# Row maxima by one transpose to eight partitions and a DMA to their row, with the zero fill of the results spread over the turns

**Trace summary.** The page is one execution under the profiler, slowest core; times in us unless marked ns, Lnnn a source line. Parts: engine busy times, 40 slices in busy tenths (PEclk is TensorE's granted clock), DMA queues, the critical chain, the costliest instruction groups (busy, mean ns, idle before and its releaser), DMA issues. The chain is left out here.

```text
span 2878.7 us, 54059 instructions
## 1 busy us (share of the span) xinstructions
PE 2457.9 (85%) x16096; PEld 2068.2 (72%) x16096; DVE 2072.6 (72%) x4198; ACT 1098.9 (38%) x1600; POOL 1409.4 (49%) x1257
## 2 busy tenths in 40 slices
PE   3769732978877999999999999999958999999945
PEld 1212211656656999999999999999957888888944
DVE  4899975999985666767666667667625777777843
ACT  3655452346642333333333333333313333333412
POOL 1775511656652455544545554445444666566620
PEclk9989855999997999999999999999979999999965
DMA  8452945012117000000000000000003222222259
GB/s 193 121 129 79 249 93 115 0 51 66 58 61 237 10 17 17 17 17 17 15 12 16 17 17 17 15 13 11 11 10 94 71 71 78 74 62 69 76 190 291
DMA packets 201330, 199.63 MB, mean 69 GB/s; under 512 B 21214, under 2 KB 173788, under 8 KB 200192
## 3 DMA queue, kind: packets, MB, share of 16 engines
q1 hardware_dynamic: 172032, 133.12, 17.5%
q10 hardware_dynamic: 10752, 33.04, 3.8%
q0 software_dynamic: 18432, 32.34, 3.4%
HBM read 100.58 MB, written 96.99 MB: 69 GB/s over the span
## 5 line engine op out<-in xcount | busy, mean ns | idle before, releaser
L1965 POOL DMA_INDIRECT slots_x<-xg,sslot x256 | 253.5, 990 | 500.5 <-DVE sslot L1717 363.5
L1122 PE MATMUL ps<-va,pt 128*128 128x129 f32 x4096 | 498.0, 274 | 0.0
L833 ACT ACTIVATE pt<-ps 128x512 f32<-128x512 f32 x512 | 299.6, 597 | 485.8 <-PE ps L921 471.5
L1122 PEld LDWEIGHTS ps<-va,pt 128*128 128x128 f32 x4096 | 480.7, 191 | 3.5
L1989 POOL DMA_INDIRECT y_tok<-ye,ids x320 | 321.6, 1005 | 239.0 <-DVE ye L1780 144.6
L1660 DVE TENSOR_REDUCE nmax<-ps 128x1 f32<-128x1024 f32 x256 | 305.5, 1214 | 12.1 <-PE ps L1133 11.8
L1232 PE MATMUL ps<-w_sb,hm 128*128 128x128 f32 x2560 | 302.8, 277 | 0.0
L919 PE MATMUL ps<-qt,xt 128*128 128x256 f32 x1024 | 295.8, 289 | 1.5 <-DVE qt L1725 1.4
L1232 PEld LDWEIGHTS ps<-w_sb,hm 128*128 128x128 f32 x2560 | 296.4, 194 | 0.1
L921 PE MATMUL ps<-qt,xt 128*128 128x256 f32 x1024 | 288.6, 282 | 0.0
L920 PE MATMUL ps<-qt,xt 128*128 128x256 f32 x1024 | 288.5, 282 | 0.0
(11 more groups left out here) (307 smaller groups left out, 5534.3 us busy)
## 6 DMA issues: line engine op xcount, KB each, us to landing
slots_x<-p SPq DMA_DIRECT2D x80, 288.0 KB, 4.1
xe<-slots_x SPq DMA_DIRECT2D x80, 288.0 KB, 3.0
xin<-in_x SPq DMA_DIRECT2D x32, 512.0 KB, 3.3
y_tok<-zeros SPq DMA_DIRECT2D x64, 256.0 KB, 3.2
hm<-y_tok SPq DMA_DIRECT2D x32, 512.0 KB, 5.2
out<-ot ACTq DMA_DIRECT2D x32, 512.0 KB, 3.9
xc<-in_x SPq DMA_DIRECT2D x48, 256.0 KB, 5.6
res<-xc SPq DMA_DIRECT2D x32, 256.0 KB, 6.7
```

What stands on the lines that cost most here:

```text
L833: nc.scalar.activation(pt[:, qq % 2, 2 * kp:2 * kp + 2, :], ps[:, 4 + kp % 2, :].rearrange("p (k n) -> p k n", k=2), ACT.Exp).then_inc(exp ...
L1122: ins = mm(ps[:, 6 + q % 2, 0:C + 1], pt[:, q // 2 % 2, k, q % 2 * P:(q % 2 + 1) * P], va[:, k, :], start=(k == 0), stop=(k == TILES - 1))
L1965: g.indirect_dma_start(slots_x, bass.IndirectOffsetOnAxis(sslot[:, k:k + 1], 0), xg[:, k, :], None, bounds_check=SLOTS - 1, oob_is_err=Fal ...
```

**Old kernel.**

| | us |
|---|---|
| median of 3 runs | 2839.05 |
| lowest, highest | 2837.38, 2889.61 |
| span of the profiled execution | 2878.7 |
| TensorE (matmul) busy in the whole span | 2457.9 |
| VectorE busy in the whole span | 2072.6 |
| stretch 890 to 930 us: TensorE busy, granted clock, DMA | 36.73, 0.87, 274 GB/s |
| stretch 930 to 970 us: TensorE busy, granted clock, DMA | 40.00, 1.00, 1 GB/s |
| stretch 1500 to 1540 us: TensorE busy, granted clock, DMA | 40.00, 1.00, 15 GB/s |
| stretch 1500 to 1540 us: VectorE busy, ScalarE, GpSimd | 27.77, 13.29, 19.70 |

**Computes.**

```python
x = _L0_conv_ref(x, ...)
t = _to_tokens(x)                      # (32, 1024, 128)
t = t + _L1_attn_ref(_ln_t(t), W_k, W_q, W_v)
t = t + _L1_ffn_ref(_ln_t(t), ...)

def _L1_attn_ref(x, W_k, W_q, W_v):
    K = jnp.einsum('btd,dk->btk', x, W_k)
    Q = jnp.einsum('btd,dq->btq', x, W_q)
    V = jnp.einsum('btd,dv->btv', x, W_v)
    scores = jnp.einsum('bqd,bkd->bqk', Q, K)
    attn = jax.nn.softmax(scores, axis=2)
    return jnp.einsum('bta,bav->btv', attn, V)

def _L1_ffn_ref(h, ...):
    ...
    y_tok = ybuf[idx, pos_g] * (prb * kept)[:, None]   # a token over capacity has a zero row
```

**Change tried.** The eight one-column transposes become one transpose of the 128 x 8 tile `nmax` to eight partitions of PSUM, and it moves ahead of the token transposes. VectorE copies these 8 x 128 values to a new tile `nrow`, and a DMA from SyncE's queue writes them as one row of 1024 into `qt`; TensorE waits for that DMA. The loop of 64 zero fills is gone; each of the 32 query turns issues two of them behind its row DMA.

```diff
--- before.py
+++ after.py
@@ -340,6 +340,7 @@
         amat = as_("amat", [P, 2, C], F32R)
         wv = as_("wv", [P, 2, C], F32R)
         nmax = as_("nmax", [P, TILES])
+        nrow = as_("nrow", [TILES, P], F32R)
         ones = as_("ones", [P, P])
         gw = as_("gw_sb", [P, E])
         gb = as_("gb_sb", [P, TILES * E])
@@ -400,6 +401,7 @@
         ln1_ready, xn_ready = sem("ln1_ready"), sem("xn_ready")
         ln2_ready, xg_ready = sem("ln2_ready"), sem("xg_ready")
         xh_ready, xl_ready, qh_ready, ql_ready, nm_ready = (sem(n) for n in ("xh_ready", "xl_ready", "qh_ready", "ql_ready", "nm_ready"))
+        nrow_ready = sem("nrow_ready")
         st_full, exp_done = sem("st_full"), sem("exp_done")
         av_full, av_free = sem("av_full"), sem("av_free")
         lg_ready, ex_ready, oh_ready = sem("lg_ready"), sem("ex_ready"), sem("oh_ready")
@@ -598,9 +600,16 @@
 
             sp.wait_ge(zeros_set, 1)
             y_rows = y_tok.rearrange("(n k p) c -> n p k c", k=4, p=P)
-            with sp.Fori(0, B * HW // N512) as i:
-                sp.dma_start(y_rows[bass.ds(i, 1), :, :, :].rearrange("n p k c -> p (n k) c"),
-                             zeros[:, :].rearrange("p (k c) -> p k c", c=C)).then_inc(y_zero, 16)
+
+            def turn(t):
+                if t.query:
+                    sp.wait_ge(nrow_ready, t.b + 2)
+                    sp.dma_start(f32(qt[0:1, 1 - t.par, 0, :]).rearrange("o (k n) -> o k n", k=TILES), f32(nrow[:, :])).then_inc(nm_ready, 16)
+                    for k in range(2):
+                        sp.dma_start(y_rows[bass.ds((t.b + 1) * 2 + k, 1), :, :, :].rearrange("n p k c -> p (n k) c"),
+                                     zeros[:, :].rearrange("p (k c) -> p k c", c=C)).then_inc(y_zero, 16)
+
+            all_turns(sp, turn)
             sp.wait_ge(y_zero, 16 * CHUNKS)
 
             sp.wait_ge(scat_st, B * TILES * 16)
@@ -1136,7 +1145,7 @@
 
                 if t.back:
                     pe.wait_ge(ql_ready, b + 1)
-                    pe.wait_ge(nm_ready, b + 1)
+                    pe.wait_ge(nm_ready, b * 16 + 16)
                 scores(0, 0)
                 if t.back:
                     t.free(pe, "values")
@@ -1192,15 +1201,13 @@
                 maximum(6)
                 maximum(7)
                 attend(6)
+                if t.query:
+                    t.free(pe, "negmax")
+                    pe.wait_ge(b_free, t.b_["max6"] + 1)
+                    nc.tensor.transpose(t.at("negmax")[0:TILES, 0:P], nmax[:, :], ident).then_inc(a_full, 1)
                 if t.tokens:
                     pe.wait_ge(xn_ready, b + 3)
                     transposes("xT", lambda k: xn[:, k * P:(k + 1) * P])
-                if t.query:
-                    t.free(pe, "negmax")
-                    pe.wait_ge(b_free, t.b_["max6"] + 1)
-                    for j in range(TILES):
-                        ins = nc.tensor.transpose(t.at("negmax")[0:1, j * P:(j + 1) * P], nmax[:, j:j + 1], ident)
-                    ins.then_inc(a_full, 1)
                 attend(7)
 
             all_turns(pe, turn)
@@ -1722,8 +1729,9 @@
                 update(6)
                 if t.query:
                     t.full(dve, "negmax")
-                    v.tensor_copy(qt[0:1, nxt, 0, :], t.at("negmax")[0:1, :]).then_inc(nm_ready, 1)
-                    dve.wait_ge(nm_ready, b + 2)
+                    wait_at_least(dve, nm_ready, b * 16 + 16)
+                    v.tensor_copy(nrow[:, :], t.at("negmax")[0:TILES, 0:P]).then_inc(nrow_ready, 1)
+                    dve.wait_ge(nrow_ready, b + 2)
                     dve.sem_inc(a_free, 1)
                 if t.tokens:
                     dve.wait_ge(xh_ready, b + 3)
```

**Outcome.** The kernel now needs 2.2% more time.

The changed kernel took 2898.07 us (median of 4 executions, 2893.31 to 2899.88). The kernel before took 2839.05, 2837.38, 2889.61 and 2884.07 us in the same comparison. The ratio formed against its short executions is 1.0216, 95% interval 1.0193 to 1.0239. The profile shown before is of a 252 us execution (span 2878.7), and the two shortest executions of the kernel before are, by their times, of the other kind.

What follows compares the result with a forecast made beforehand. TensorE was taken to bound the query turns; a 0.95 us later scores start, including 0.24 us of load delay, gave 29 us over 31 turns, with 1 or 2 us perhaps returned by the burst's end: 2867 us, range 2843 to 2893.

Steps and rivals of the forecast that it cites:

- the turns' cost: End of the query turns: scores start later in the 31 turns followed by scores, 29 us in all.
- the delay of a turn: End of each query turn: the row arrives about 1515.3 against a scores start at 1514.34, 0.95 us later.
- The start of VectorE's copy of the maxima: End of a turn: copy could begin at 1512.86, where the cast began, following update 6, and end at 1513.1.
- The row of maxima: Row DMA between VectorE and scores: about 1.9 us to land plus some 0.1 us semaphore hop each way, arriving about 1515.3.
- TensorE bounds the turns: Stage of about 38.6 us per turn: TensorE busy 40.00 of 40 us, so any delay there counts in full.
- The delay of TensorE's own loads: End of a turn: TensorE waits about 0.94 us for the maximum; loads end near 1514.66 instead of 1514.42, 0.24 us later.
- VectorE's saved microsecond: Most of VectorE's 1.21 us one-partition cast removed: worth nothing, as VectorE idles a quarter of the time.
- The spread zero fill: Zeros of 512 KB a turn issued behind the row: nothing waits for them; the burst's end may return 1 or 2 us.

**Why the prediction was wrong.**

Forecast were 2867 us, 1.0% above 2839, within 2843 to 2893. Measured were 2898 us and a ratio of 1.0216 (1.0193 to 1.0239).

**The main cause of the measured 2.2% is not the change.** It is a loop of the convolution stage, in lines that the change doesn't touch, that takes 199 or 252 us from one execution to the next. The executions of the kernel before that the ratio was formed with (2837 and 2839 us) have the short loop by their times, and all four executions of the changed kernel beside them were at the long one's times. With both kernels at the long loop the changed one took 2893.56 us against 2882.09, a ratio of 1.0036 (1.0022 to 1.0050), and the medians over all executions with the long loop are 9.8 us apart. So some 10 of the 59 us between 2839 and 2898 go to the change.

**What makes the loop long or short** is how many of VectorE's casts and subtractions in it start while one of GpSimd's subtractions runs. Alone a cast takes 0.42 us and a subtraction 0.69; caught in this way they take up to 2.65 and 2.93. In the long loop 57 of 115 operations are caught, in the short one 29 of 114. A single added wait, which lets GpSimd's first subtraction of an image start only behind both casts for the next one, left 28 of 116 caught and took the kernel before from 2882.09 to 2842.39 us, with no long execution left. Both lengths came in the kernel before, in the same kernel with the zero fill alone spread (2832 and 2893 us), in the changed kernel with its transpose put back behind the token transposes (2848 and 2901) and, by its time, in the changed kernel itself (2841 once in 15 executions; 5 of 36 for the kernel before). What picks the length in an execution was not found.

**The step that failed first: the sum stood on the wrong base.** It added the turns' cost, read in a profile with a span of 2878.7 us, to a median of 2839.05 us that the profile's execution was not one of. On the base that the profile belongs to, the same 29 us give about 2910 us; on the median they give 2867. The spread of 2837 to 2890 us was in the table, and was not traced to a stage. This alone put the forecast some 45 us too low (2884 for the median with the long loop, against 2839), and the next step hid part of it by an error the other way (31 turns of 0.53 us too much are 16 us), so the forecast missed its range by only 5 us.

**The second step that failed: the delay of a turn, 0.95 us forecast, 0.42 us measured** (38.91 against 38.49 us a turn).
- The start of VectorE's copy of the maxima was taken to be where the cast of the kernel before began, since that was put down to the end of the update of tile 6. The cast had really waited for the eight transposes, whose matmuls ended at 1512.82 us, 0.04 us ahead of it. Behind one transpose the copy does follow the update, and starts 0.81 us behind the transpose's load, not 1.07. With the eight transposes moved to the same place the cast stayed at 1.08. This saves 0.26 us. The copy took 0.28 us, where 0.25 were put in.
- The row of maxima needed 1.94 us from the copy's end to the scores. The forecast added a hop of 0.1 us at each end to the 1.9 us of the smallest DMAs, 2.1 us, and rounded the arrival up to 2.2. The 1.9 us were a fair size and already held most of the way. For DMAs issued from GpSimd's queue the page DMA: Bandwidth & Descriptors of the Trainium skill, section Anatomy of one DMA — SWDGE (gpsimd) path, puts the fixed cost at some 2 us, mostly in the confirmation of the write. The row DMA comes from SyncE's queue, and its 1.94 us are near that figure; no run here shows how they are divided beyond the 0.68 us of its issue.

**What held.** TensorE bounds the turns and had no slack. The delay of TensorE's own loads by the uncovered wait for the last maximum was sized rightly: attend 7's loads end 2.89 us behind the transpose's load, 0.26 us later than before (2.63), where 0.24 were forecast. The transpose in front of the token transposes does wait 0.8 to 1.0 us for the last maximum. With the order changed alone, eight transposes kept, the turns grew by 0.95 us and the kernel to 2920 us. VectorE's saved microsecond brought nothing; it idled even more than the quarter of the time that was said (busy 27.77 of 40 us). The way of the row of maxima (transpose, copy, DMA) sets the start of the scores: with the transpose put back behind the token transposes the turn stayed at 38.91 us and TensorE waited 1.16 instead of 0.14 us for that row. So in the changed kernel the two delays don't add up, the uncovered wait lies almost wholly inside the row's way. The spread zero fill alone left full turns at their length.

**What was missed.** The first turn runs in part while the granted clock is at 0.50 (1.2 GHz). Before, the clock was back at 1.00 (2.4 GHz) 1.6 us behind the first transpose of the maxima; in the changed kernel it came back 15.6 us behind it, and that turn took 41.2 us instead of 35.8. With the transpose put back behind the token transposes the turn took 36.8, and with the order changed alone, eight transposes and no row DMA, it took 35.9. So neither the early place nor the row DMA does this by itself; both together cost some 5 of the 17.9 us by which the turns of the two profiles differ (1208.7 and 1190.8). TensorE's small busy time ahead of the first transpose does not explain it: it was 3.33 of 6 us in the changed kernel and 3.31 with the order changed alone, where the clock was back after 3.5 us.

**What stays open.** The turns of the profiles differ by 17.9 us, the medians of the long executions by 9.8. The profiled execution of the kernel before is near the short end of its long ones (its span of 2878.7 us answers to some 2880.5, of 2878.66 to 2892.53), and that of the changed kernel near the long end (2899.08, of 2888.57 to 2901.23). The part behind the turns varies from 788.4 to 796.9 us between traces, and no trace settles the rest. With the added wait in both kernels, and the loop at 210.5 us, the changed one was 32 us slower (2874.36 against 2842.39), 24.8 us of this in the turns. Some 10 us come from every second turn, where the copy starts 0.36 us later and the row takes 2.21 to 2.50 instead of 1.94 us (1219.0 us of turns against 1208.7 without the added wait). In each of these turns a load of 8 KB of instructions starts 0.66 to 1.06 us behind the start of the copy. But with the transpose put back behind the token transposes one turn has such a load at 0.62 us and its row takes 1.89 us, so the load alone does not explain it, and the cause was not found. So the change's own cost is 0.4% in the two programs compared, and an added wait elsewhere brought it to 1.1%.

**What to carry to other kernels.**

Before a difference is added to a median, see that the profile it was read in is of an execution with that median's time; where executions of one program lie 50 us apart, take two profiles and set their stages side by side. A DMA between two engines can pay here only if its 1.9 us lie under work that TensorE has anyway, and if that work does not hold back the DMA's input; no run here reached such a place. Whatever is moved ahead of covering work brings its own wait with it (0.95 us a turn). A minimum, a median and a maximum hide a second group of nearly half: take the mean too. Where a short VectorE operation can start under a long GpSimd one on SBUF, try ordering it ahead by a semaphore: here one wait was worth 1.4% against the long executions of the kernel before, and 0.7% in the changed kernel (2893.56 to 2874.36 us).

**What the runs showed of the hardware.**

- VectorE's 128 x 512 cast from SBUF to SBUF took 0.42 us alone and up to 2.65 us when it started while a 128 x 1024 subtraction ran on GpSimd, and it ended 0.28 us behind that; a 128 x 512 subtraction with two SBUF inputs took 0.69 us alone and 2.74 to 2.93 us when it started so, and ended 0.55 us behind. A cast already under way when GpSimd's subtraction started kept its 0.42 us. The same program settled into one of two rhythms for the whole loop, 53 us apart.
- A transpose with 8 columns as weights took 0.08 us of weight load and 0.27 us of matmul, as long as one with a single column, of which eight took 0.74 us of loads.
- A 4 KB DMA from eight partitions of SBUF to one took 1.94 us from the end of VectorE's copy to the first weight load that waited for it, 0.68 us of it on the issuing queue.
- The granted clock came back from 0.50 to 1.00 between 1.6 and 15.6 us behind the first transpose of the maxima. TensorE had been busy 3.3 of the 6 us ahead of it both where it took 15.6 us and where it took 3.5 (the order changed alone).
